# Softmax divided on the probabilities instead of on the attention's result

**Trace summary.** How to read it: one execution, slowest core, us unless ns; L and a number is a source line. 1 busy time by engine, 2 the same in 40 slices (tenths; PEclk the granted TensorE clock), 3 DMA queues, 4 the chain that set the end, 5 groups by cost and what they waited for, 6 DMA issues and landing times. The chain is left out here.

```text
span 443.4 us, 12223 instructions
## 1 busy us (share of the span) xinstructions
PE 396.7 (89%) x4594; PEld 342.2 (77%) x4594; DVE 296.5 (67%) x670; ACT 219.1 (49%) x584; POOL 262.2 (59%) x235
## 2 busy tenths in 40 slices
PE   8786878999999999999999887888899889998896
PEld 4785767788788889788788676666788788896684
DVE  2747565787777688688688676685376576775154
ACT  4336244645645546546545644543113446664463
POOL 9787194788789978978975748344133365531000
PEclk9989898999999999999999999999999999999999
DMA  8842121012111311111000000000300312100044
GB/s 231 273 118 78 44 68 51 1 49 62 37 49 50 93 48 53 51 48 49 15 14 8 1 3 2 2 3 2 95 1 2 95 37 93 51 13 0 10 136 148
DMA packets 13780, 24.21 MB, mean 55 GB/s; under 512 B 1483, under 2 KB 9355, under 8 KB 13723
## 3 DMA queue, kind: packets, MB, share of 16 engines
q1 hardware_dynamic: 13723, 23.43, 17.3%
HBM read 17.00 MB, written 3.21 MB: 46 GB/s over the span
## 5 line engine op out<-in xcount | busy, mean ns | idle before, releaser
L610 ACT COPY probsT<-p_pT 128x392 f32<-128x392 f32 x64 | 28.0, 489 | 68.8 <-PE p_pT L361 68.8
L804 POOL TENSOR_TENSOR patch_lo<-patches,patch_hi 128x768 fp32r<-128x768 f32 x19 | 35.8, 1885 | 27.6 <-ACT patch_hi L550 27.6
L738 DVE TENSOR_REDUCE row_max<-p_s 128x16 f32<-128x784 f32 x32 | 31.2, 975 | 23.8 <-PE p_s L343 23.7
L880 POOL TENSOR_SCALAR xn_all<-h_all,small 98x256 f32<-98x256 f32 x32 | 39.4, 1230 | 3.3
L877 POOL TENSOR_TENSOR small<-small 98x1 f32<-98x1 f32 x32 | 18.1, 566 | 35.9 <-DVE small L776 35.9
L566 ACT COPY v_blocks<-p_s 49x128 f32<-49x128 f32 x128 | 33.3, 260 | 6.8 <-PE p_s L402 4.0
L617 ACT ACTIVATE probs<-scores 128x392 f32<-128x392 f32 x64 | 30.9, 532 | 11.2 <-DVE scores L743 11.2
L361 PE MATMUL p_pT<-consts,probs 128*128 128x128 f32 x256 | 34.9, 279 | 0.0
L361 PEld LDWEIGHTS p_pT<-consts,probs 128*128 128x128 f32 x256 | 27.4, 141 | 9.3 <-issue 9.3
L743 DVE TENSOR_TENSOR scores<-p_s,row_max 128x392 f32<-128x392 f32 x64 | 33.2, 561 | 1.1
L833 POOL TENSOR_SCALAR xn<-h_tile,small 128x256 f32<-128x256 f32 x26 | 32.1, 1235 | 2.7
(11 more groups left out here) (177 smaller groups left out, 1127.3 us busy)
## 6 DMA issues: line engine op xcount, KB each, us to landing
patches<-in_patchesT SPq DMA_DIRECT2D x22, 384.0 KB, 3.4
out_rows<-final SPq DMA_DIRECT2D x8, 392.0 KB
w_e<-in_L_ffn_Wqkv SPq DMA_DIRECT2D x8, 384.0 KB, 3.5
k_blocks<-in_patchesT SPq DMA_DIRECT2D x4, 384.0 KB, 7.5
h_all<-h_tile SPq DMA_DIRECT2D x13, 98.0 KB
wo_e<-in_L_ffn_Wo SPq DMA_DIRECT2D x8, 128.0 KB, 2.6
k_blocks<-in_L_tok_W SPq DMA_DIRECT2D x2, 384.0 KB, 4.8
k_blocks<-in_L_attn_w_qkv SPq DMA_DIRECT2D x1, 768.0 KB, 9.8
```

The source lines that it names most:

```text
L738: nc.vector.tensor_reduce(row_max[:], view(p_s, 0, P, 0, [[512, STRIPS], [T, SH], [1, T]]), AX, ALU.max).then_inc(dve_max, 1)
L804: nc.gpsimd.tensor_tensor(patch_parts[u % 2][1][:], raw_patches(u), patch_parts[u % 2][0][:].bitcast(F32), ALU.subtract).then_inc(pool_plo, 1)
L880: nc.gpsimd.tensor_scalar(xn2_all[0:TOK, u * D:(u + 1) * D], h_all[0:TOK, u * D:(u + 1) * D], moments2[0:TOK, 0:1], rstd2[0:TOK, 0:1], ALU ...
```

**Old kernel.**

- median of 3 runs: 447.04 us (446.52 to 450.07)
- profiled execution: 445.19 us, span 443.4 us, granted clock 0.988
- PE busy: 396.7 us, 89% of the span
- DVE busy: 296.5 us, 67%
- ACT busy: 219.1 us, 49%
- POOL busy: 262.2 us, 59%
- reciprocals turned, L437, 68 to 310 us: 64 matmuls, 12.3 us
- result multiplied, L794, 100 to 260 us: 20, mean 352 ns

**Reference program.**

```python
h = _L0_tok_ref(x, L0_tok_W, L0_tok_b)
h = h + _L0_attn_ref(_layernorm(h, axis=-1), L0_attn_w_qkv, L0_attn_w_proj, L0_attn_b_proj)
h = h + _L0_ffn_ref(_layernorm(h, axis=-1), L0_ffn_Wr, L0_ffn_Wqkv, L0_ffn_Wo)
...
    attn = jnp.einsum('bqhd,bkhd->bhqk', Q, K) * scale
    attn = jnp.where(causal, attn, jnp.asarray(NEG_INF, attn.dtype))
    attn = jax.nn.softmax(attn, axis=-1)
    out = jnp.einsum('bhqk,bkhd->bqhd', attn, V).reshape(B, S, dim)
    return out @ w_proj + b_proj
```

**Change tried.** VectorE multiplies the probabilities in place by the reciprocals, in two halves of 8 heads each, before TensorE turns them. The spread of the reciprocals (GpSimd), their transposes (TensorE) and their copy (ScalarE) are gone, and so is the multiplication of the result; ScalarE copies the result out of PSUM instead. The tile of the spread reciprocals and the semaphores that belonged to it are dropped (their declarations are left out below).

```diff
...
@@ -350,12 +348,14 @@
 
             def transpose_probs(t):
 
-                wait(pe, act_inv, t)
                 wait(pe, act_xT, image_count(turned_by(t)))
                 wait(pe, dve_xlo, image_count(turned_by(t)))
                 wait(pe, act_pT, 2 * t)
                 for half, dst in enumerate((p_t0, p_t1)):
-                    wait(pe, act_exp, 2 * t + half + 1)
+                    wait(pe, dve_norm, 2 * t + half + 1)
+                    if half == 0:
+                        wait(pe, act_x2T, upto(t - 2))
+                        wait(pe, act_lg, upto(t - 3))
                     for g in range(HPAIRS // 2):
                         hp = half * HPAIRS // 2 + g
                         last = nc.tensor.transpose(dst[:, g * P:(g + 1) * P],
@@ -363,7 +363,7 @@
                     last.then_inc(pe_pT, 1)
 
             def project(t):
-                wait(pe, dve_attn, t + 1)
+                wait(pe, act_attn, t + 1)
                 wait(pe, dve_res, t)
                 wait(pe, dve_h, BORROWED[-1] + 1)
                 for c in range(DC):
@@ -428,21 +428,11 @@
                                                 start=n == 0 and c == 0, stop=n == 2 and c == KC - 1)
                 last.then_inc(pe_h, 1)
 
-            def inverse_sums(t):
-                wait(pe, pool_wide, t + 1)
-                wait(pe, act_pT, 2 * t + 1)
-                wait(pe, act_x2T, upto(t - 1))
-                wait(pe, act_lg, upto(t - 2))
-                for c in range(DC):
-                    last = nc.tensor.transpose(p_t0[:, c * P:(c + 1) * P],
-                                               row_wide[:, c * P:(c + 1) * P], ident)
-                last.then_inc(pe_inv, 1)
-
             def attend(t):
 
                 wait(pe, act_pT, 2 * (t + 1))
                 wait(pe, act_v, 4 * (t + 1))
-                wait(pe, dve_attn, t)
+                wait(pe, act_attn, t)
                 for half in range(2):
                     for b in range(IMGS):
                         for g in range(4):
@@ -457,7 +447,6 @@
             def route(t):
                 wait(pe, act_x2T, t + 1)
                 wait(pe, act_pT, 2 * upto(t + 4) - 1)
-                wait(pe, act_inv, upto(t + 3))
                 for c in range(DC):
                     last = nc.tensor.matmul(p_t0[0:TOK, 0:E], xn2T[:, c * TOK:(c + 1) * TOK],
                                             w_router[:, c * E:(c + 1) * E], start=c == 0, stop=c == DC - 1)
@@ -466,7 +455,6 @@
             def second_rows(t):
                 wait(pe, pool_xn2, t + 1)
                 wait(pe, act_pT, 2 * upto(t + 3) - 1)
-                wait(pe, act_inv, upto(t + 2))
                 wait(pe, act_x2T, t)
                 for c in range(DC):
                     row = t * D + c * P
@@ -534,7 +522,6 @@
                     if u not in BORROWED:
                         embed(u)
                 if exists(t - 1, PAIRS):
-                    inverse_sums(t - 1)
                     attend(t - 1)
                 if t > PAIRS:
                     keep_clock_up(nc, consts, p_s, 4)
@@ -640,10 +627,9 @@
                 for u in TURNED.get(t, ()):
                     normal_high(u)
                 if exists(t - 1, PAIRS):
-                    wait(act, pe_inv, t)
-                    wait(act, dve_attn, t - 1)
-                    nc.scalar.copy(view(row_wide, 0, P, 0, [[TOK, DC], [T, IMGS], [1, T]]),
-                                   view(p_t0, 0, P, 0, [[P, DC], [TP, IMGS], [1, T]])).then_inc(act_inv, 1)
+                    wait(act, pe_av, t)
+                    wait(act, pe_proj, t - 1)
+                    nc.scalar.copy(attnT[:], p_av[:, 0:DC * TOK]).then_inc(act_attn, 1)
 
         @block.vector
         def _(dve):
@@ -769,12 +755,17 @@
                     nc.vector.bn_aggr(moments2[0:TOK, :], stats2[0:TOK, :]).then_inc(dve_mom2, 1)
                 if exists(t, PAIRS):
                     wait(dve, dve_sum, t + 1)
-                    wait(dve, pool_wide, t)
                     nc.vector.reciprocal(row_inv[:], row_sum[:]).then_inc(dve_rec, 1)
                 if exists(t - 2, PAIRS):
                     wait(dve, dve_mom2, t - 1)
                     nc.vector.tensor_scalar(var_eps2[0:TOK, :], moments2[0:TOK, 1:2], EPS, None, ALU.add
                                             ).then_inc(dve_eps2, 1)
+                if exists(t, PAIRS):
+                    wait(dve, dve_rec, t + 1)
+                    for half in range(2):
+                        some = view(probs[t % 2], 0, P, half * HPAIRS * TP, [[TP, HPAIRS], [1, T]])
+                        nc.vector.tensor_tensor(some, some, view(row_inv, 0, P, half * HPAIRS, [[1, HPAIRS], [0, T]]),
+                                                ALU.mult).then_inc(dve_norm, 1)
                 for u in new:
                     if u in BORROWED:
                         first_moments(u)
@@ -787,11 +778,6 @@
                     if u not in BORROWED:
                         embedded(u)
                         first_stats(u)
-                if exists(t - 1, PAIRS):
-                    wait(dve, act_inv, t)
-                    wait(dve, pe_av, t)
-                    wait(dve, pe_proj, t - 1)
-                    nc.vector.tensor_tensor(attnT[:], p_av[:, 0:DC * TOK], inverse, ALU.mult).then_inc(dve_attn, 1)
                 for u in new:
                     if u not in BORROWED:
                         first_moments(u)
@@ -860,11 +846,6 @@
                 g, i = t // GP + 1, t % GP
                 for u in TURNED.get(t, ()):
                     normalize(u)
-                if exists(t - 1, PAIRS):
-                    wait(pool, dve_rec, t)
-                    wait(pool, dve_attn, t - 1)
-                    nc.gpsimd.tensor_copy(view(row_wide, 0, P, 0, [[HD, HEADS], [1, HD]]),
-                                          view(row_inv, 0, P, 0, [[1, HEADS], [0, HD]])).then_inc(pool_wide, 1)
                 if exists(g, GROUPS):
                     if i >= 2:
                         head_blocks(g, i)
```

More of the change, by code:

```diff
@@ L199, in build_attention @@
         b_high = scores[:, D:2 * D].bitcast(F32R)
-        row_wide = sb("row_wide", D)
-        inverse = row_wide[:, 0:DC * TOK]
         attnT = sb("attnT", DC * TOK)
@@ L232, in build_attention @@
             sem(n) for n in ("s_half", "s_pads", "s_clear", "s_mask", "s_ones", "s_bhigh", "s_brows"))
-        pe_h, pe_xT, pe_qk, pe_v, pe_s, pe_pT, pe_inv, pe_av, pe_proj, pe_x2T, pe_lg = (
-            sem(n) for n in ("pe_h", "pe_xT", "pe_qk", "pe_v", "pe_s", "pe_pT", "pe_inv", "pe_av", "pe_proj",
+        pe_h, pe_xT, pe_qk, pe_v, pe_s, pe_pT, pe_av, pe_proj, pe_x2T, pe_lg = (
+            sem(n) for n in ("pe_h", "pe_xT", "pe_qk", "pe_v", "pe_s", "pe_pT", "pe_av", "pe_proj",
                              "pe_x2T", "pe_lg"))
-        act_wtok, act_wqkv, act_phi, act_xT, act_v, act_exp, act_pT, act_inv, act_x2T, act_lg, act_kb = (
-            sem(n) for n in ("act_wtok", "act_wqkv", "act_phi", "act_xT", "act_v", "act_exp", "act_pT", "act_inv",
+        act_wtok, act_wqkv, act_phi, act_xT, act_v, act_exp, act_pT, act_attn, act_x2T, act_lg, act_kb = (
+            sem(n) for n in ("act_wtok", "act_wqkv", "act_phi", "act_xT", "act_v", "act_exp", "act_pT", "act_attn",
                              "act_x2T", "act_lg", "act_kb"))
@@ L241, in build_attention @@
                              "dve_cos", "dve_sin", "dve_kb"))
-        dve_max, dve_sub, dve_sum, dve_rec, dve_attn, dve_res, dve_st2, dve_mom2, dve_eps2 = (
-            sem(n) for n in ("dve_max", "dve_sub", "dve_sum", "dve_rec", "dve_attn", "dve_res", "dve_st2",
+        dve_max, dve_sub, dve_sum, dve_rec, dve_norm, dve_res, dve_st2, dve_mom2, dve_eps2 = (
+            sem(n) for n in ("dve_max", "dve_sub", "dve_sum", "dve_rec", "dve_norm", "dve_res", "dve_st2",
                              "dve_mom2", "dve_eps2"))
-        pool_plo, pool_rstd, pool_xn, pool_turn, pool_kb, pool_wide, pool_rstd2, pool_xn2 = (
-            sem(n) for n in ("pool_plo", "pool_rstd", "pool_xn", "pool_turn", "pool_kb", "pool_wide", "pool_rstd2",
+        pool_plo, pool_rstd, pool_xn, pool_turn, pool_kb, pool_rstd2, pool_xn2 = (
+            sem(n) for n in ("pool_plo", "pool_rstd", "pool_xn", "pool_turn", "pool_kb", "pool_rstd2",
                              "pool_xn2"))
```

**Effect.** Change in run time: +6.4%.

The changed kernel takes 477.77 us (median of 4, 472.31 to 478.59) against 446.87 us before: a ratio of 1.064, interval 1.0574 to 1.0706. The forecast was 447.0 us, no change. The profiled execution took 477.76 us (span 475.7 us); the mean granted TensorE clock fell from 0.988 to 0.950.

What follows compares the result with a forecast made beforehand. TensorE nearly full, with value steps ended by ScalarE's copies and query/key steps between TensorE and VectorE; +1 (query/key), -0.5 (last steps), +0.5 (drain), less 1 to 3 us back, gave 447.0 us, no change, range 443.0 to 450.5.

Steps and rivals of the forecast that it cites:

- the subtraction of that shape: VectorE's existing 128x392 subtraction, used to price each of the two added multiplications at 0.56 us, 1.12 us together.
- the prediction's own sum: Query/key steps: 1.12 us added, 0.65 hidden, so the embedding's addition ends at 162.35 us; scores had started at 162.29.
- TensorE's freed time: Query/key steps: the 0.4 us without two transposes turns into a wait, 0 to +0.1 us in each of 14 steps.
- Steps with values and no tile to embed: Among the 14 of 32 steps with values: ScalarE's value copies do not depend on the transposes, so no gain.
- a gain of 0.5 us in all: Last steps, nothing to project: VectorE's 0.86 us wait plus 0.36 saved holds the 1.12; no change, perhaps -0.5 us.
- 0 to 0.1: Added time in us per query/key step, 14 steps, +1 us in all, from the scores waiting for the embedding's addition.
- The sum: Whole kernel: +1 - 0.5 + 0.5, about +1 us at most, less 1 to 3 us given back.
- The 1 to 3 us that steps bound by TensorE alone were to give back: A few steps bound by TensorE alone gain from the removed transposes, -1 to -3 us in all.
- The strongest way to slower: TensorE's freed time worth nothing, 14 query/key steps each pay 0.47 us, 6.6 us: 453.6 us; slower by over 1%: 0.19.

**Why the prediction was wrong.**

**The main cause.** The kernel went from 446.87 to 477.77 us because the new multiplication of the probabilities reads both of its operands from SBUF and runs on VectorE while GpSimd works from SBUF: each holds the other up. With nothing changed but the place of the reciprocals, PSUM instead of SBUF, and the waits that this asks for, all 64 multiplications took 555 to 565 ns instead of 894 on average, and the kernel took 457.55 us: 20.2 of the 30.9 us. With two such multiplications a step alone added to the kernel before, their result read by nobody, it took 470.23 us. The collision also lowers TensorE's clock, and part of the 20.2 us is that: of the 32 attention steps, counted from 0, steps 4 to 23 took 167.7 us before and 190.1 changed, and 183.9 when idle matmuls held the clock at 1.00 there.

The Trainium skill states this in "SBUF — State Buffer", section "Who interferes with whom": a VectorE instruction with two SBUF inputs contends with a GpSimd instruction that reads SBUF, and the second to issue waits for the first. The trace agrees: a multiplication that started 0.35 us behind a 1.84 us GpSimd instruction took 1.92 us and ended 0.43 us after it, and its twin right after took 0.56 us; GpSimd's power, which started while the first multiplication ran, took 0.89 instead of 0.57 us. Where the pair started first, it took 1.04 us and the power 0.92.

**The step that failed.** The prediction priced the two multiplications that VectorE gains in a step at 0.56 us each "from the subtraction of that shape", 1.12 us together. The shape was right and the memory was not: the subtraction reads the scores from PSUM and only the row maxima from SBUF. In the 14 steps from step 4 on in which GpSimd splits patches into high and low parts just ahead of them, the pair took 2.21 to 2.46 us; in the others 1.04 or 1.05. Of the 2.39 us in a query/key step, 0.65 could hide in VectorE's wait for the queries and keys; the rest moved the embedding's addition, which the next scores wait for. TensorE waited for it 20.5 us between 65 and 345 us, against 1.1 before, and the step grew from 9.16 to about 10.6 us. The path was right: the prediction's own sum, with 2.39 in place of 1.12, delays the scores by 1.33 us (161.88 + 2.39 - 0.65 - 162.29), and the step lost 1.45.

**The step that was missing.** The prediction let TensorE's freed time turn into a wait at no cost. Where TensorE waits more or does less, its granted clock fell to 0.5 in this kernel: eight times in the attention stage against once before. Four idle matmuls in the new waits of the steps that embed gave back 6.3 us of the changed kernel (471.44 us) while the collisions stayed. With the reciprocals in PSUM, and so without collisions, five falls remain from the last eight steps on; four idle matmuls in each of these steps took that kernel from 457.55 to 451.42 us. Lost work on TensorE is not needed for that: the kernel before with two multiplications a step added, which kept all its transposes, shows seven falls. "TensorE: Matmul & The Clock Gate" of the Trainium skill, Part 1, says that the throttled state is the default and activity lifts it, and lists two states, 1.2 and 2.4 GHz; the trace shows 0.5 and 1.0 and mixtures within a stretch.

**What held.** Steps with values and no tile to embed did not gain from the lost transposes: in steps 7, 15, 19, 22, 23 and 27 they took 6.84 to 6.85 us before and after, since ScalarE's value copies end them: the scores waited for those nine times, 8.1 us in all before and 10.0 after. In the last steps, where a gain of 0.5 us in all was forecast, the last three steps became 0.24, 0.13 and 0.08 us shorter in the changed kernel. And with the reciprocals in PSUM, query/key steps that embed a tile took 9.21 to 9.41 us against 9.16 to 9.20: 0.02 to 0.22 longer, where 0 to 0.1 was forecast.

**What is left of the loss.** The sum comes closer, but is still short, for an instruction that GpSimd cannot hold up at a clock that is mostly up: with the reciprocals in PSUM and the late matmuls the kernel is 0.8% (0.45 to 1.15) slower than before, about 3.5 us, where no change was forecast. In the traces 1.7 us of it are step 1, which embeds two tiles (13.79 to 15.51 us); the clock was at 0.5 for six stretches of 1 us there, and for two before. Another 0.6 us are the two query/key steps that embed no tile: there the scores waited 1.4 us for VectorE's sines even before, and the longer row costs 0.32 us a step (8.11 to 8.43 us), where 0 to 0.1 was forecast. The 1 to 3 us that steps bound by TensorE alone were to give back did not come: with the reciprocals in PSUM no step from 4 to 23 is more than 0.02 us shorter than before.

**The strongest way to slower** in the prediction was put at 453.6 us, from the full delay of 0.47 us in each of 14 query/key steps. It named the right path, VectorE's row ahead of the embedding's addition, at a third of the price: the measured loss of such a step with a tile to embed is 1.45 us at a clock that stays up.

**What to carry to other kernels.**

Price a VectorE instruction by a row with the same operands' memories, not only the same shape, and look in the timeline at what GpSimd runs at that moment: two operands in SBUF behind a GpSimd instruction of 1.8 us can cost 1.9 us instead of 0.56, while a pair that started ahead of GpSimd's instruction took the 1.04 us that it takes undisturbed. If such an instruction has to run beside a busy GpSimd, one small operand in an idle PSUM bank takes the collision away, as the 16 reciprocals did here. When a change takes work from TensorE, or makes it wait, read the granted clock of the stretch before counting the time as free.

**What was not expected of the hardware.**

- The collision works both ways: GpSimd's power of one column took 881 ns on average instead of 566, and went back to 567 with the reciprocals in PSUM.
- Two instructions a step whose result nobody needs, 64 in all, on an engine that was busy 67% of the span, cost 23.2 us.
- More work made the kernel faster: 68 idle matmuls took the changed kernel from 477.77 to 471.44 us, as the stretch from 100 to 260 us then ran at a granted clock of 1.00 instead of 0.95.
